# Second-half projections of a Mamba block moved out of a burst: extra units in a PSUM rotation, and one unit per scan step

### What does this kernel compute?

```python
# x: (B=32, N=64, T=64, 2) points; 2048 tokens of width 64
V = 1500 * obstacle_cost(x) + logsumexp_c(log_prob(x, c)) - log(32)      # token stage
xz = V @ W_in.T;  x, z = split(xz);  x = silu(x)                         # prologue products
x_dbl = x @ W_xproj.T;  dt_r, Bm, Cm = split(x_dbl)
dt = softplus(dt_r @ W_dt.T + b_dt)
for n in range(16):                                                      # forward and backward over 64 positions
    h_n = scan(exp(dt * A_n), dt * x * Bm_n);  y += Cm_n * h_n
y = (y + D * x) * silu(z)                                                # then gate, W_out, layernorm
# and after it: routed feed-forward, attention, mixture of experts, each with a layernorm
```

### Which lines change?

All pairs of banks now come from one rotation over four pairs in the token stage, in which V, x, dbl and dt of the first half stand between the blocks as units of their own. Both z products and all products of the second half move to the scan stage: in steps 1, 2, 3, 4, 6 and 7 TensorE puts one of them into the pair that C's copy has just emptied, and ScalarE copies it out before the next B is spread there. The activations on those copies follow in steps 5 to 14. y is accumulated one step behind from step 1 on. The second half's dt and dt * x (two operations) and its part of V go from VectorE to GpSimd; the relu of the first half's dt goes from ScalarE to VectorE. W_dt times its projection is made before the first block is finished, not at block 17. The selector's copy and the shared-expert sum on GpSimd are cut into smaller pieces, and y goes into other buffers, so its taking no longer waits for the routed weights.

```diff
+        ORDER = list(range(24)) + ["V"] + [24, 25, "x"] + [26, 27, 28, "dbl"] + [29, 30, 31, None, "dt"]
+        def slot(unit):
+            at = 2 * (ORDER.index(unit) % 4)
+            return banks(at, at + 2)
-        yz = [view(17 * K, [TOK]), view(15 * K, [TOK])]
+        yz = [du, u]
@@ gpsimd
-            pool.tensor_copy(sel[:], sel32[:].unsqueeze(2).broadcast_to([96, 32, P])).then_inc(sem("sel_ready"), 1)
+                if 11 <= k < 27 and k % 2:
+                    add_shared(k // 2 - 5)
+                if k in (6, 8, 28, 30):
+                    pool.tensor_copy(sel[:, rows_], sel32[:, rows_].unsqueeze(2).broadcast_to([96, 8, P]))\
+                        .then_inc(sem("sel_ready"), 1)
             obstacle_part(3)
+            pool.tensor_tensor(expsum[:, ts], expsum[:, ts], logmax[:, ts], ALU.add).then_inc(sem("lse_ready"), 1)
+            pool.tensor_tensor(V[:, ts], obstacle[:, ts], expsum[:, ts], ALU.add).then_inc(sem("V_ready"), 1)
@@ gpsimd, scan steps
+                if k == 11:
+                    pool.tensor_tensor(delta[:, HALF:TOK], delta[:, HALF:TOK], du[:, HALF:TOK], ALU.add)
+                if k == 13:
+                    pool.tensor_tensor(du[:, HALF:TOK], delta[:, HALF:TOK], u[:, HALF:TOK], ALU.mult)
@@ scalar, scan steps
+            def second_half(k):
+                if k == 1:
+                    take_turned(1, dBu_slot(k + 1))
+                if k == 2:
+                    act.activation(half_of(u, 1), dBu_slot(k + 1), ACT.Copy).then_inc(sem("kept"), 1)
+                if k == 3:
+                    act.activation(half_of(zg, 1), dBu_slot(k + 1), ACT.Copy).then_inc(sem("kept"), 1)
+                if k == 4:
+                    act.activation(half_of(zg, 0), dBu_slot(k + 1), ACT.Copy).then_inc(sem("kept"), 1)
+                if k == 5:
+                    silu(half_of(u, 1), "u_ready")
+                if k == 6:
+                    act.activation(rest[1][0:96], dBu_slot(k + 1)[0:96], ACT.Copy).then_inc(sem("kept"), 1)
+                if k == 7:
+                    act.activation(half_of(delta, 1), dBu_slot(k + 1), ACT.Identity, bias=bdt[:, 0:1])
+                    plane(1, 0, rest[1])
+                if k == 8:
+                    silu(half_of(zg, 1), "z1_ready")
...
+                if k == 14:
+                    silu(half_of(zg, 0), "z0_ready")
@@ scalar, end of the token stage
-            softplus_take(0, 1)
             softplus_exp(0)
-            plane(0, 2)
+            softplus_ln(0)
+            plane(0, 2, rest[0])
+            obstacle_part(3, 7)
             log_sums(1)
-            softplus_ln(0)
@@ tensor
             for k in range(3):
                 likelihoods(k)
+            pe.wait_ge(sem("mamba_loaded"), MAMBA_LOADS * 16)
+            pe.matmul(slot("x")[:, 0:DI], Wxd[:], WdtT[:], start=True, stop=True).then_inc(sem("Wd_done"), 1)
             for k in range(BLOCKS):
                 take_max(k)
+                if k == 0:
+                    pe.wait_ge(sem("Wd_ready"), 1)
@@ tensor, scan steps
+            def second_half(k):
+                to = dBu_slot(k + 1)
+                if k in taken:
+                    pe.wait_ge(sem("C_copied"), k + 1)
+                if k == 1:
+                    turn_V(1, to)
+                if k == 2:
+                    project(to, 1, 0, "x_projected")
+                if k == 3:
+                    project(to, 1, 1, "z_projected")
+                if k == 4:
+                    project(to, 0, 1, "z_projected")
+                if k == 6:
+                    project_u(to[0:96], 1, WxT[:], "dbl_done")
+                if k == 7:
+                    project_u(to, 1, WdT[:], "dt_done")
...
-            turn_V(1)
             next_B(1)
-            project(x_banks(1), 1, 0, "x_projected")
-            project(z_banks(1), 1, 1, "z_projected")
-            project_u(x_banks(1), 1, WdT[:], "dt_done")
-            project_u(dbl_banks(1), 1, WxT[:], "dbl_done")
...
-            for k in range(6, 2 * NS):
+            for k in range(1, 2 * NS):
                 next_C(k)
+                second_half(k)
                 accumulate(0, k - 1)
                 if k + 1 < 2 * NS:
                     next_B(k + 1)
                 accumulate(1, k - 1)
@@ vector
-            combine(1)
-            step_sizes(0)
+            event(dve.tensor_tensor(delta[:, 0:HALF], delta[:, 0:HALF], du[:, 0:HALF], ALU.add), "delta_ready", 1)
+            event(dve.tensor_tensor(du[:, 0:HALF], delta[:, 0:HALF], u[:, 0:HALF], ALU.mult), "du_ready", 1)
@@ vector, scan steps
-                    if k == 2 and d == 0:
-                        plane_rest(1, 1)
-                if k == 4:
-                    plane_rest(1, 2)
-                if k == 5:
-                    step_sizes(1)
+                if k == 8:
+                    plane_rest(1, 1, rest[1])
+                if k == 12:
+                    plane_rest(1, 2, rest[1])
```

More of the change, by code:

```diff
@@ L239, in block_rows, with slot_before @@
             return x[:, k // 2, 32 * (k % 2):32 * (k % 2) + 32]
[L241 to L267, removed]
+        ORDER = list(range(24)) + ["V"] + [24, 25, "x"] + [26, 27, 28, "dbl"] + [29, 30, 31, None, "dt"]
+        def slot(unit):
+            at = 2 * (ORDER.index(unit) % 4)
+            return banks(at, at + 2)
+        def slot_before(unit):
+            at = ORDER.index(unit) - 4
+            return ORDER[at] if at >= 0 else None
         block = ctx.enter_context(nc.Block())
@@ L390, in add_shared @@
             def add_shared(n):
-                l, e = n // 2, slice(8 * (n % 2), 8 * (n % 2) + 8)
-                pool.tensor_tensor(table[:, l, e], table[:, l, e], WsT[:, l, :].unsqueeze(1).broadcast_to([HID, 8, HID]),
+                l, e = n // 4, slice(4 * (n % 4), 4 * (n % 4) + 4)
+                pool.tensor_tensor(table[:, l, e], table[:, l, e], WsT[:, l, :].unsqueeze(1).broadcast_to([HID, 4, HID]),
                                    ALU.add).then_inc(sem("table_ready"), 1)
@@ L428, in _ @@
                         .then_inc(sem(f"hC_ready{d}"), 1)
+                if k == 11:
+                    pool.wait_ge(sem("sp_relu"), 1)
+                    pool.wait_ge(sem("sp_ln"), 2)
+                    pool.tensor_tensor(delta[:, HALF:TOK], delta[:, HALF:TOK], du[:, HALF:TOK], ALU.add)\
+                        .then_inc(sem("delta_ready"), 1)
+                if k == 13:
+                    pool.wait_ge(sem("delta_ready"), 2)
+                    pool.tensor_tensor(du[:, HALF:TOK], delta[:, HALF:TOK], u[:, HALF:TOK], ALU.mult)\
+                        .then_inc(sem("du_ready"), 1)
             pool.wait_ge(sem("onehot64"), 1)
@@ L521, in half_of, with take_turned @@
                 return x[:, HALF_TOKENS[half]]
-            def take_turned(half):
+            def take_turned(half, at):
                 act.wait_ge(sem("V_turned"), half + 1)
[L525 to L553, removed]
+                act.activation(VT[:, half, :], at[:, 0:BANK], ACT.Copy).then_inc(sem("VT_ready"), 1)
             def softplus_exp(half):
-                act.wait_ge(sem("dt_abs"), half + 1)
                 act.activation(half_of(delta, half), half_of(delta, half), ACT.Exp, scale=-1.0).then_inc(sem("sp_e"), 1)
@@ L561, in softplus_ln, with plane @@
                 act.activation(half_of(delta, half), half_of(delta, half), ACT.Ln, bias=1.0).then_inc(sem("sp_ln"), 1)
[L563 to L565 removed]
+            def plane(half, n, x):
                 if n == 0:
                     act.wait_ge(sem("dbl_done"), half + 1)
[L568 removed]
                 else:
                     act.wait_ge(sem(f"rest{n}_ready"), half + 1)
[L571 removed]
+                act.activation(planes[0:96 - 32 * n, HALF_TOKENS[half]], x[0:96 - 32 * n], ACT.Copy)\
+                   .then_inc(sem(f"plane{n}_ready"), 1)
@@ new lines, in silu @@
+            def silu(x, ready):
+                act.preload_act_table_set("silu_and_others")
+                act.activation(x, x, ACT.Silu).then_inc(sem(ready), 1)
+                act.preload_act_table_set("natural_log_exp_and_others")
+            def second_half(k):
+                if k == 0:
+                    act.wait_ge(sem("obs_done"), 4)
+                    act.activation(obstacle[:, HALF_TILES[1]], obstacle[:, HALF_TILES[1]], ACT.Copy, scale=OBS_W)\
+                       .then_inc(sem("obs_scaled"), 1)
+                if k == 1:
+                    take_turned(1, dBu_slot(k + 1))
+                if k == 2:
+                    act.wait_ge(sem("x_projected"), 2)
+                    act.activation(half_of(u, 1), dBu_slot(k + 1), ACT.Copy).then_inc(sem("kept"), 1)
+                if k == 3:
+                    act.wait_ge(sem("z_projected"), 1)
+                    act.activation(half_of(zg, 1), dBu_slot(k + 1), ACT.Copy).then_inc(sem("kept"), 1)
+                if k == 4:
+                    act.wait_ge(sem("z_projected"), 2)
+                    act.activation(half_of(zg, 0), dBu_slot(k + 1), ACT.Copy).then_inc(sem("kept"), 1)
```

(109 more changed lines are left out.)

117 lines of the change are left out of this document (32 added, 85 removed).

### What did one profiled run look like?

One profiled execution on the slowest core, in us unless ns is written; L12 is line 12 of the kernel. 1 busy time (PEld: TensorE's weight loads), 2 busy tenths in 40 slices (PEclk: granted clock), 3 DMA queues, 4 the chain that ended last, 5 costly groups with the idle time before them and its releaser, 6 DMA issues.

```text
span 576.6 us, 5665 instructions
## 1 busy us (share of the span) xinstructions
PE 445.2 (77%) x1786; PEld 218.5 (38%) x1786; DVE 409.0 (71%) x497; ACT 264.4 (46%) x353; POOL 228.1 (40%) x125
## 2 busy tenths in 40 slices
PE   3998689478969878878787499997777289999910
PEld 1443344223423333333332296586566232222310
DVE  5999958667899999999998553215537725555575
ACT  2776477884735554455553112113212144555421
POOL 2778744353968887688888301000020000000000
PEclk9998999777989999899999655559555559999975
DMA  5840022222222100000000300000000000000001
GB/s 163 338 110 6 19 74 64 64 64 67 70 64 64 38 0 0 0 1 0 1 1 1 73 1 0 1 1 1 0 1 1 0 1 0 1 1 1 0 0 36
DMA packets 26674, 19.16 MB, mean 33 GB/s; under 512 B 6503, under 2 KB 24344, under 8 KB 26264
## 3 DMA queue, kind: packets, MB, share of 16 engines
q1 hardware_dynamic: 26360, 18.31, 10.7%
q10 hardware_dynamic: 288, 0.52, 0.3%
HBM read 9.39 MB, written 0.52 MB: 17 GB/s over the span
## 4 chain that ended last, share of the span: by engine, by line
PE 41%; DVE 33%; ACT 12%; issue 7%; POOL 5%; DMA 1%; SPq 0%; DVEq 0%; POOLq 0%; ACTq 0%
DVE scanbufs L1274 7%; DVE arena L1274 7%; PE ps L1077 6%; PE ps L1059 5%; DVE ps L1265 5%; ACT arena L622 5%; PE ps L763 3%; PE ps L752 3%; PE ps L955 2%; PE ps L937 2%; PE ps L959 2%; POOL arena L380 2%; PE ps L1066 2%; PE ps L930 1%; PE ps L1012 1%
## 5 line engine op out<-in xcount | busy, mean ns | idle before, releaser
L622 ACT ACTIVATE arena<-arena,Aneg 128x1008 f32<-128x1008 f32 x64 | 72.3, 1136 | 76.9 <-DVE arena L1274 38.7
L427 POOL TENSOR_TENSOR arena<-scanbufs,arena 128x1024 f32<-128x1024 f32 x32 | 75.8, 2388 | 33.7 <-issue 15.2
L1274 DVE TENSOR_TENSOR_SCAN scanbufs<-arena,ps 128x1024 f32<-128x1024 f32 x32 | 71.4, 2274 | 5.4 <-ACT arena L622 4.9
L825 PE MATMUL ps<-arena,sel 96*128 96x512 bf16 x128 | 41.1, 406 | 42.2 <-DVE arena L1274 16.0
L1274 DVE TENSOR_TENSOR_SCAN arena<-arena,ps 128x1024 f32<-128x1024 f32 x32 | 71.5, 2274 | 1.4 <-ACT arena L622 0.6
L1414 DVE TENSOR_TENSOR arena<-arena,ps 128x512 f32<-128x512 f32 x64 | 41.1, 683 | 38.3 <-PE ps L1066 38.3
L840 PE MATMUL ps<-arena,ident 128*128 128x512 f32 x128 | 63.0, 616 | 0.2 <-POOL arena L427 0.2
L730 ACT ACTIVATE arena<-ps,b 128x512 f32<-128x512 f32 x64 | 40.5, 683 | 36.8 <-PE ps L1059 36.8
L380 POOL TENSOR_TENSOR arena<-arena 128x512 f32<-128x512 f32 x32 | 41.9, 1310 | 30.0 <-ACT arena L481 30.0
L763 PE MATMUL ps<-max_parts,minus_ident 128*128 128x512 f32 x128 | 38.7, 427 | 12.0 <-DVE max_parts L1189 12.0
L427 POOL TENSOR_TENSOR h<-scanbufs 128x1024 f32<-128x1024 f32 x16 | 37.7, 2355 | 24.5 <-issue 17.3
(11 more groups left out here) (203 smaller groups left out, 680.4 us busy)
## 6 DMA issues: line engine op xcount, KB each, us to landing
wsel<-arena SPq DMA_DIRECT2D x64, 128.0 KB, 2.2
arena<-in_WrT SPq DMA_DIRECT2D x1, 2048.0 KB, 9.1
scanbufs<-in_points SPq DMA_DIRECT2D x6, 256.0 KB, 4.8
w<-in_w SPq DMA_DIRECT2D x3, 512.0 KB, 5.3
arena<-in_compact SPq DMA_DIRECT2D x4, 256.0 KB, 4.1
arena<-in_x SPq DMA_DIRECT2D x1, 1024.0 KB, 4.9
scanbufs<-in_points ACTq DMA_DIRECT2D x2, 256.0 KB, 3.8
scanbufs<-centered SPq DMA_DIRECT2D x16, 32.0 KB, 2.7
```

The lines of the kernel that those rows point to most:

```text
L427: pool.tensor_tensor(hC[d][k % 2], Ccopy[k % 2], hs[d][k % 2], ALU.mult)\
L622: act.activation(dA[d].rearrange("p (b l) -> p b l", l=L)[:, :, lo:lo + L - 1], dl[:, :, lo:lo + L - 1], ACT.Exp, scale=Aneg[:, d, n:n + 1 ...
L825: mm = pe.matmul(slot[:, q * BANK:(q + 1) * BANK], sel[:, row, :], planes[:, half * HALF + q * BANK:half * HALF + (q + 1) * BANK], start=T ...
L1274: dve.tensor_tensor_scan(o, a, x, 0.0, ALU.mult, ALU.add).then_inc(sem(f"scanned{d}"), 1)
```

### How long did it take before?

| what | value |
| --- | --- |
| median of 3 | 579.22 us |
| profiled execution | 578.44 us, span 576.6 us |
| busy, share of the span | TensorE 77%, VectorE 71%, ScalarE 46%, GpSimd 40% |
| chain that ended last | TensorE 41%, VectorE 33%, ScalarE 12%, issue 7%, GpSimd 5% |
| VectorE busy in 30 to 60 us, 90 to 120 us | 28.62 us, 23.07 us |
| VectorE busy in 120 to 150 us, 150 to 180 us | 20.47 us, 29.79 us |
| VectorE busy in 180 to 210 us | 29.83 us |

### Did it help?

The edit cost 1.2% of the run time.

| | before | after |
| --- | --- | --- |
| median of 4 executions | 579.84 us | 586.69 us |
| ratio, 95% interval | | 1.0122 (1.008 to 1.0164) |
| profiled execution, its span | 578.44, 576.6 us | 587.89, 586.1 us |
| block 24's maximum starts | 77.13 us | 77.68 us |
| last exponential ends | 104.76 us | 113.64 us |

The change made the kernel slower by 1.2%. The rows with instructions are made from the same instructions in the two timelines of VectorE and, for the exponential, of ScalarE. Of the 9.5 us between the spans, 5.55 had been lost when the scan stage started: 0.55 up to block 24 and 8.3 from there to the last exponential, of which 3.3 came back between that exponential and step 0. Another 3.84 were lost in the scan stage, and the stages behind it are equal. The scan stage was forecast to gain.

The account below looks back on a forecast made before the run. VectorE was taken to bound the settled scan stage and the token stage's blocks. From 579.2 us, minus 6.5 (scan stage), minus 3 (before step 0), plus 1 (start), it forecast 570.7 us, between 564 and 577.

Parts of the forecast that it names:

- 6.5 us gained in the scan stage: Scan stage: 17 us lost at its start before; about 10 lost anew or remaining, so 6 to 7 us gained.
- the seam: Last exponential to scan step 0's multiplication: 8.0 us falls to about 4.7, 3 us gained.
- The token stage's blocks themselves stay as they are: Token stage: its blocks stay unchanged, bound by VectorE; no gain or loss.
- nothing to 0.3 us late for the three projections: Scan steps with a projection product: the chain from C's copy to B's spread is 0 to 0.3 us late.
- 7 to 8 us of new waits in the whole scan stage: Scan stage: losses from late projections, other products, step 1 and table loads, put at about 7 to 8 us.
- 2.5 late: Scan step 1: it also has the diagonal products, 3.75 us at worst, and is 2.5 us late.
- Some 1 more: Scan step 5: the table loads around silu cost some 1 us more.
- 1.2 for the product: Scan steps with the two products that aren't projections: each is 1.2 us late.
- About 1 us at the start: Kernel start: the early wait for the weights and the copy of W_dt's product costs about 1 us.
- About 2.5 us: Scan stage: two of the second half's extra operations stay on VectorE and take about 2.5 us.
- The burst's end: Scan stage start: the change dissolves the burst of products behind which VectorE waited 4.11 us for TensorE.
- The strongest way to the other side: Late B repeats and rotation holds blocks up: both stages lose 4 us net, 583 us; slower by over 0.5% had 0.07.

Follow-up runs that it names:

- all four orders mended: Changed kernel with likelihoods two blocks ahead from block 24, W_dt's product beside V's turning, gaps filled in five scan steps, diagonal products early: 564.18 us, ratio 0.966 against before.

### Why was the prediction wrong?

The prediction said 570.7 us, faster, with 6.5 us gained in the scan stage, 3 at the seam between the last exponential and the scan, 1 lost at the start and nothing in the token stage's blocks. The kernel took 586.69 us, 1.0122 times before (1.0095 when it was measured again). By the profiles the scan stage lost 3.8 us, the seam gained 3.3, the start up to block 24 lost 0.6, and the blocks from there on lost 8.3. It lost because TensorE, which takes its work in order, was given two orders in which it must wait for ScalarE with nothing to do.

**"The token stage's blocks themselves stay as they are" was the step that failed first, and it is the largest single cause.** V, x and x_dbl now stand in the rotation of four bank pairs, while TensorE still works three blocks ahead. With an extra unit among them, three blocks ahead means the pair of the very block whose maximum has just been subtracted, so TensorE waits for that block's exponential before x's product and before the likelihoods of blocks 25, 27, 28, 30 and 31: 1.11 us four times, 1.21 and 2.26 once, 7.9 us in all. The kernel before worked two blocks ahead here. From the maximum of block 24 to the last exponential the kernel before took 27.6 us, the change 36.0 and 33.4 in two profiles. With the look-ahead set to two blocks, and x and x_dbl put behind the likelihoods of their iteration, the stretch took 27.0 us and the kernel 574.58 us, 0.9947 times before: only TensorE's order was changed, and the sign is turned. Of the 9.0 us between the first profile and that one, 6.4 are the waits (33.4 against 27.0, both at a granted clock of 1.00 in this stretch) and 2.6 the half clock that followed them in the first profile. The prediction took the blocks for bound by VectorE. In the middle of the stage it was busy 28.62 of 30 us, but from block 24's maximum to the last exponential only 20.1 of 27.6 us, so there it did not set the pace even before the change.

**In the scan steps, "nothing to 0.3 us late for the three projections" failed in its chain.** The prediction added up one step from the scans to B and left out that the backward accumulation stands ahead of the next C. The loop is C's copy 1.03, product 1.13, accumulation 1.91, B 0.43, accumulation 1.72, C 0.45: 6.7 us against VectorE's 5.6, and VectorE waited 1.01 us before each of steps 4 and 5. Expected were 7 to 8 us of new waits in the whole scan stage (the prediction's own terms add up to 5.9 to 6.8); measured were 16.2. With the accumulations moved into the two gaps in which TensorE waited, and nothing else, steps 0 to 31 took 193.9 us instead of 200.7 and the kernel 578.52 us (0.9983); about 2.7 of these 6.8 us are a half clock in step 6 that did not come, told below.

**Step 1 "2.5 late" was too small.** VectorE waited 4.24 us before step 2 and 2.73 before step 3. The diagonal products of both directions are queued in this step, those of the forward accumulation before B and those of the backward one before C; only one was counted. With them made early, where TensorE idled, the two waits were 2.11 and 1.01 us, 3.85 less, and the kernel took 575.39 us (0.9956), not all of it by this edit.

**"Some 1 more" for the table loads left out what the idle time did to the clock.** They delayed C's copy in step 6, TensorE idled 3.5 us meanwhile, and the x_dbl product behind it ran at half clock and took 3.73 us, where dt's product with as many passes took 1.98 a step later: VectorE waited 1.22 us before step 6's scan and 4.31 before step 7, 5.5 in all, where the prediction had 1 for the loads and 1.2 for the product. In the profile with the diagonal products made early the same idle time of 3.5 us left the clock at 1.00, the product took 1.96 us and the two waits were 1.22 and 1.58. So 2.7 us came with the half clock, and the other 2.8 are near the 2.2 forecast. The Trainium skill, "ScalarE: Activation LUTs", section "What ACT_TABLE_LOAD costs", gives 1.283 us for a load and 1.38 for a drain with it, 2.66 for each switch. The trace agrees on the load (1.28) but shows no drain here: silu starts at 160.32, 1.30 us after the first load's start, and the decays 1.30 us after the second's.

**"About 1 us at the start" for W_dt's early product was too small, but other things made up for it.** The product held likelihoods 3 back by 1.28 us in each of five profiles. In two of them TensorE then ran at a granted clock of 0.55 to 0.56 from 17.3 to 21.1 us; in three the clock was 1.00. Block 23's maximum came 0.8 to 4.3 us later in these five, 2.6 in the mean, than the 70.1 us of two profiles without the early product. In the kernel before, of which there is one profile, it came at 73.5, so by then the rest of the change had won back about as much as the product cost. With the product moved to block 21 alone the kernel took 582.74 us (1.0075), and that interval overlaps the change's second measurement.

**"About 2.5 us" for the two operations left on VectorE was too small.** They took 4.3 us: the second, of 32 partitions, took 2.80 us, where the same shape had taken 1.20 in the token stage. The Trainium skill, "SBUF — State Buffer", section "SBUF: two separate sides", says that a VectorE operation with two SBUF inputs and a GpSimd operation that reads SBUF need a shared port pair, which one of them holds for its whole instruction while the other is blocked. The trace agrees in that this operation began at 209.64 us, behind GpSimd's multiplication of 209.00 to 211.36, and ended at 212.44, 1.1 us after it, but no run isolated it.

**What was right.** The seam: from the end of the last exponential to step 0, 8.0 us became 4.65, a gain of 3.3 where 3 was forecast. The burst's end: in steps 0 to 6 the change was 8.0 us ahead of the kernel before, and lost 8.8 us in steps 6 to 9 and 3.0 behind them.

The strongest way to the other side named in the prediction, that the late B repeats and that the rotation holds blocks up behind x and x_dbl, at 583 us, is in outline what happened. It was priced as a tail and was the main case; in detail the blocks were held up by the look-ahead, not by the products themselves. With all four orders mended the kernel took 564.18 us, 0.975 times before by the medians, where the change was forecast at 0.985. So the order in TensorE's queue hid a gain. How much of the 0.975 is the change's own idea is not shown, since the kernel before was not given the same edits.

### What carries over to other kernels?

When an extra unit is put into a rotation of n buffers, the producer's look-ahead shrinks by one for every block that has the unit between itself and its predecessor in the same buffer; count the distance in units, not in blocks, and shorten the look-ahead in the program's order before the hardware does it by waiting. For an in-order engine, add up the closed loop from one of its instructions to the same one a step later, with everything queued between and every wait for another engine; it must be shorter than the step of the engine that bounds. An engine that must wait for a copy should have independent work queued in front of that wait. With such work the clock stayed up in step 6 in both profiles that had it; without it, it fell in four of five.

### What did the runs show of the hardware?

TensorE's granted clock made short waits cost more than themselves, but not every time. In the token stage five profiles have the same wait of 2.21 to 2.26 us, among others of 1.11. Behind it groups of passes that take 1.13 us took 2.04 to 2.08 in four of them, and the mean granted clock from block 24 to the last exponential was 0.90, 0.90, 0.90 and 0.95; the fifth stayed at 1.00. These stretches took 36.0, 35.9, 34.9, 33.7 and 33.4 us. In scan step 6 five profiles have the same wait of 3.51 us. Behind it the x_dbl product took 3.73 us in three, 3.49 in one and 1.96 in one. Behind the wait of 1.28 us at the start the clock fell in two of five. What decides between the two outcomes the runs don't show.

Two table loads on ScalarE between activations cost 1.30 us each from their start to the next activation's.

A subtraction of 32 partitions by 1024 on VectorE took 2.79 or 2.80 us in the scan stage of all seven profiles of changed kernels and 1.20 or 1.21 in the token stage.

The stages behind the scan, untouched by every edit, took 263.3 to 267.2 us in the eight profiles. So the time of a single execution carries some 4 us that belong to none of the edits; single stages, measured between fixed instructions, agreed within 0.5 us where the code was the same in the scan stage (200.3 to 200.8 us) but only within 4 us in the first 24 blocks.
